# Value products summed by sixteen accumulating array transposes on TensorE, without VectorE's fold

**Profile.** One profiled execution on the slowest core, in us unless ns is written; L12 is line 12 of the kernel. 1 busy time (PEld: TensorE's weight loads), 2 busy tenths in 40 slices (PEclk: granted clock), 3 DMA queues, 4 the chain that ended last, 5 costly groups with the idle time before them and its releaser, 6 DMA issues.

```text
span 582.7 us, 15258 instructions; the slowest of 8 cores (572.3 to 582.7 us)
## 1 busy us (share of the span) xinstructions
PE 481.1 (83%) x6648; PEld 324.1 (56%) x6648; DVE 404.8 (69%) x925; ACT 290.7 (50%) x566; POOL 65.3 (11%) x60
## 2 busy tenths in 40 slices
PE   5747869867796979796858868799989999989987
PEld 3423435542353545365546656677867677767764
DVE  4843444789963844755555615769998789799985
ACT  3768999850465587542314012033157877931120
POOL 8120000010156345100000000000000000000000
PEclk9957999996799999895755679699999999999999
DMA  8563000068005001021111100000000000000001
GB/s 232 161 134 88 2 1 2 2 156 169 2 9 105 2 3 12 19 32 23 22 24 23 21 3 3 4 3 1 0 1 0 2 0 2 0 1 1 1 1 36
DMA packets 34015, 18.98 MB, mean 33 GB/s; under 512 B 19164, under 2 KB 32668, under 8 KB 33244
## 3 DMA queue, kind: packets, MB, share of 16 engines
q1 hardware_dynamic: 33948, 18.00, 13.7%
HBM read 11.18 MB, written 6.72 MB: 31 GB/s over the span
## 4 chain that ended last, share of the span: by engine, by line
PE 39%; DVE 27%; ACT 16%; issue 8%; DMA 8%; SPq 1%; POOL 1%; DVEq 0%; ACTq 0%; POOLq 0%
PE ps L906 6%; PE ps L1161 4%; DVE bands L1124 4%; PE ps L1191 3%; PE ps L456 3%; PE ps L486 3%; DMA bands<-q_out 3%; DVE arena L800 3%; DVE bands L1114 2%; ACT L242 2%; ACT arena L502 2%; PE ps L1171 2%; PE ps L347 2%; ACT arena L511 2%; ACT arena L509 2%
## 5 line engine op out<-in xcount | busy, mean ns | idle before, releaser
L456 PE MATMUL ps<-bands 128*128 128x256 bf16 (+1 forms) x256 | 46.6, 278 | 27.4 <-ACT arena L502 11.9
L1161 PE MATMUL ps<-bands,const_sb 128*128 128x256 f32 x256 | 63.9, 405 | 2.6 <-DVE bands L1114 2.6
L1161 PEld LDWEIGHTS ps<-bands,const_sb 128*128 128x128 f32 x256 | 51.5, 204 | 12.2 <-DVE bands L1114 4.4
L511 ACT ACTIVATE arena<-ps,eps 128x512 f32<-128x512 f32 x64 | 42.0, 685 | 25.1 <-PE ps L456 24.9
L906 PE MATMUL ps<-arena,bands 32*32 32x16 f32 (+1 forms) x1984 | 36.4, 211 | 19.2 <-issue 13.6
L456 PEld LDWEIGHTS ps<-bands 128*128 128x128 bf16 x256 | 18.1, 100 | 56.5 <-ACT arena L502 22.2
L906 PEld LDWEIGHTS ps<-arena,bands 32*32 32x32 f32 x1984 | 29.7, 134 | 34.1 <-issue 26.3
L822 POOL TENSOR_TENSOR arena<-arena 128x512 f32<-128x512 f32 x32 | 40.4, 1285 | 66.1 <-PE ps L486 38.0
L800 DVE TENSOR_REDUCE arena<-ps 128x2 f32<-128x512 f32 x64 | 41.0, 684 | 6.0 <-PE ps L753 5.6
L1114 DVE TENSOR_TENSOR bands<-arena,ps 128x2048 f32<-128x2048 f32 x16 | 35.8, 2278 | 2.3 <-PE ps L1153 2.3
L636 DVE TENSOR_TENSOR arena<-arena,const_sb 128x1024 f32<-128x1024 f32 x16 | 19.8, 1251 | 25.1 <-ACT arena L509 25.0
(11 more groups left out here) (268 smaller groups left out, 960.9 us busy)
## 6 DMA issues: line engine op xcount, KB each, us to landing
bands<-q_out SPq DMA_DIRECT2D x8, 384.0 KB, 5.2
w_sb<-weights_dram SPq DMA_DIRECT2D x1, 2284.0 KB, 14.4
q_out<-arena SPq DMA_DIRECT2D x8, 192.0 KB, 2.6
bands<-k_out SPq DMA_DIRECT2D x4, 384.0 KB, 5.3
q_out<-arena SPq DMA_DIRECT2D x8, 128.0 KB, 2.7
const_sb<-consts_dram SPq DMA_DIRECT2D x1, 768.0 KB, 7.8
k_out<-arena SPq DMA_DIRECT2D x4, 192.0 KB, 3.3
const_sb<-consts_dram SPq DMA_DIRECT2D x1, 592.0 KB, 7.2
```

The lines of the kernel that those rows point to most:

```text
L456: ins = pe.matmul(ps[:, BANK, t * SEQ:(t + 1) * SEQ - lo], KX[:, hk, t * P:(t + 1) * P], QX[:, h, lo:SEQ], start=True, stop=True)
L511: act.activation(PR[:, n % RING, 0:width], scores, ACT.Exp, scale=scale, bias=ZERO)\
L1161: ins = e.matmul(half(t), K("ident"), products[t][:, d * SEQ:(d + 1) * SEQ], start=(k == 0 and d == 0), stop=(d == HD - 1), skip_group_che ...
```

**Timings so far.**

| | before |
|---|---|
| time, median of 3 | 586.08 us (582.1 to 586.5) |
| profiled execution, span of the slowest core | 582.7 us (cores 572.3 to 582.7) |
| TensorE busy, whole span | 481.1 us (83%) |
| VectorE busy, whole span | 404.8 us (69%) |
| ScalarE busy, whole span | 290.7 us (50%) |
| from 380 us to the end (203 us): TensorE, VectorE, ScalarE busy | 187.83, 177.79, 94.99 us |
| granted TensorE clock in every 20 us stretch from 380 us on | 1.00 |

**Computes.**

```python
def _L1_ffn_ref(x, ...):                      # H = 16 heads, HD = 8, E = 8 experts, D = 128
    h = _rmsnorm(x, gamma1)
    q = (h @ Wq + bq).reshape(b, t, H, HD)
    kv = ((h @ Wdown + bdown) @ Wup + bup).reshape(b, t, H, 2 * HD)
    k, v = jnp.split(kv, 2, axis=-1)
    att = jnp.einsum('bthd,btgd->bthg', q, k) / np.sqrt(HD)
    att = jax.nn.softmax(att, axis=-1)
    out = jnp.einsum('bthg,btgd->bthd', att, v).reshape(b, t, D)
    x = x + (out @ Wo + bo)
    h2 = _rmsnorm(x, gamma2)
    gate = jax.nn.softmax(h2 @ Wg + bg, axis=-1)
    combined = jnp.einsum('btd,edf,bte->btf', h2, We, gate)
    return x + combined
```

**Modification.** The folds are dropped (HALVED is empty), and the product of a token tile is handed over as soon as it is written. TensorE takes all sixteen blocks, in two steps of eight, as matmuls with `is_transpose=True` that accumulate in PSUM. The four expert blocks of a token tile in g1 and the x tiles of g2 get the same flag; the expert blocks of g2 stay plain matmuls. VectorE's ORDER string is cut by the sixteen steps that the folds took, in the part of the g layers; its diff is left out here.

```diff
--- before.py
+++ after.py
@@ -47,7 +47,7 @@
 RING = 8
 GATED_ON_DVE = (0, 1, 2, 3)
 SCORES_ON_PE = (0, 1)
-HALVED = (0, 1)
+HALVED = ()
 EXP_HEADS = 4
 
 
...
@@ -1163,13 +1163,13 @@
                     ins.then_inc(sem(L + "summed"), 1)
                     for t in range(TT):
                         sums = HEADS // 2 if t in HALVED else HEADS
-                        for g in range(0, sums, 4):
+                        for g in range(0, sums, sums // 2):
                             yield 23.5 + t
                             if g == 0:
                                 e.wait_ge(*after(L + "weighted", t + 1))
-                            for n in range(g, g + 4):
+                            for n in range(g, g + sums // 2):
                                 ins = e.matmul(half(1)[:, t * P:(t + 1) * P], products[t][:, n * P:(n + 1) * P], K("ident"),
-                                               start=(t == 0 and n == 0), stop=(n == sums - 1), skip_group_check=True)
+                                               start=(t == 0 and n == 0), stop=(n == sums - 1), is_transpose=True, skip_group_check=True)
                     ins.then_inc(sem(L + "heads_t"), 1)
                     yield 28
                     e.wait_ge(*after(L + "y"))
@@ -1198,13 +1198,15 @@
                             if L == "g2_":
                                 if t == 0:
                                     e.wait_ge(*after("g2_sum"))
-                                e.matmul(token_tile, x[:, t * P:(t + 1) * P], K("ident"), start=(t == 0), stop=False, skip_group_check=True)
+                                e.matmul(token_tile, x[:, t * P:(t + 1) * P], K("ident"), start=(t == 0), stop=False, is_transpose=True,
+                                         skip_group_check=True)
                             for n in range(4):
                                 block, other = gated[:, 2 * t, n, :], K("ident")
                                 if L == "g2_":
-                                    block, other = other, block
-                                ins = e.matmul(token_tile, block, other, start=(L == "g1_" and t == 0 and n == 0), stop=(n == 3),
-                                               skip_group_check=True)
+                                    ins = e.matmul(token_tile, other, block, start=False, stop=(n == 3), skip_group_check=True)
+                                else:
+                                    ins = e.matmul(token_tile, block, other, start=(t == 0 and n == 0), stop=(n == 3),
+                                                   is_transpose=True, skip_group_check=True)
                     ins.then_inc(sem(L + "mixed"), 1)
                 if eng == "act":
                     yield from act_norm_twice(e, 0, L + "n0_", L + "n1_", 1e-6, EPS56)
```

More of the change, by code:

```diff
@@ L110 @@
         "12122322323202021111111112311021311101101313133330313002003000132230130222222220232222220312212100201031"
[L111 to L114, removed]
+        "13113333103013333313333321013312130312222222113201100210322031322203302033203332233113111311223132032301"
+        "30000002002220303223023010202113013131313131303102010012132112222221202212300021012111320333033333233013"
+        "02221321130200031000030133313311022223233310121210302101121030130202232202312002121313101313303131312312"
+        "12222221123223333333323323233"),
     pool=("2100011223330011220000131003001112121122223323323333"),
```

**Effect.** The kernel now needs 1.1% less time.

The changed kernel takes 577.23 us (median of 4 runs, 574.91 to 579.23) where the kernel before takes 585.08 us (median of 4, 582.1 to 586.5). The two medians lie 7.9 us apart. The measured ratio is 0.9894, 95% interval 0.9856 to 0.9933: 6.2 us less, with an interval of 3.9 to 8.4 us. Medians and ratios in this text leave out executions that fell in the chip's slower state. The profiled execution's own time is 578.5 us and its span 576.7 us, against a span of 582.7 us before.

A forecast was written before the change was run, and what follows sets the result against it. TensorE and VectorE, both near full in the g layers, were taken to bound the kernel alternately. Folds 8.7 us plus mixing 2 us gave 10.7 us, less 1 to 2 us: 9 us off, so 577 us, range 570 to 583 us.

The forecast's parts named there:

- Sixteen transposes cost TensorE what eight products did: In the g layers' value sums: a transpose leaves one record, a product two, so TensorE still spends 1.8 us per tile.
- The way to the other side: Transposes exceed 0.11 us or lose clock: 0.11 us more on all 256 adds 28 us, about 603 us; slower chance 0.08.
- a transpose of 477 ns in an earlier layer: Late transposes up to 477 ns against 273, cited as a sign that the granted clock may fall during a run.
- 8.7 us of folds on the chain of waits: From 380 us to the end, VectorE's folds hold 4.3% of the chain of waits; removing them takes off 8.7 us.
- TensorE would end more of the waits once the folds were gone: In the g layers, TensorE, already 92% busy, and the issue order limit the gain: 1 to 2 us taken off.
- 2 us from the mixing products: Mixing transposes in g1 save 3.6 us, g2's x tiles 0.9 us; about 2 us of these 4.5 us on the chain.

**Why the prediction was right in its number, and what its sum missed.**

The main cause: VectorE no longer folds. With that alone (mixing left as it was) the kernel took 579.2 us against 582.5 us, ratio 0.9939, and the late stage, from the last small product of the layer before g1 to the end, took 186.5 us where it took 189.5 us. The whole change brings that stage to 185.3 us. So the folds alone are 3.0 us of its 4.2 us. The mixing transposes alone gave 0.5 us at full clock and 1.2 us once the folds were gone. The folds were worth something because VectorE was full: between 520 and 560 us it was busy 39.9 of 40 us, and in the changed kernel, 3 us earlier, 36.6 of 40 us.

**Sixteen transposes cost TensorE what eight products did: right.** The line that sums the value products kept 256 records, 273 ns each against 277, at 0.109 us from one to the next, and 31.4 us of busy time against 32.2. So a transpose is twice as fast here as a product of the same shape: one record of 0.11 us in place of two. The Trainium skill, "TensorE: Matmul & The Clock Gate", section Terms, calls transpose mode 4x faster for FP32. The trace does not agree for these blocks of 128x128, and the measured factor of two stands.

**The way to the other side, a slower step or a lost clock during transposes, did not happen.** The granted clock was 1.00 through 32 transposes in a row, which took 3.66 us where 32 product records took 3.73 us, and in every stretch of 20 us from 380 to 560 us. The prediction took a transpose of 477 ns in an earlier layer, against 273, for a hint of this. It was none: the two longest transposes there (474 and 477 ns) lie in stretches where the granted clock already stood at 0.50 before they started (132 to 136.6 us, 264 to 274 us). The Trainium skill, same page, Part 4 (PE-mode transpose), says that the full clock does not engage for transpose mode, as it does not count as TensorE being busy in the same way. Here the clock stayed full across 32 of them with products before and after; what a longer run would do is not shown.

The clock did matter on the other side. With the mixing products alone made transposes, which only shortens TensorE's work, five of eight cores lost clock in the profiled execution and took 190.6 us for the late stage, where the other three took 189.0 us. The kernel took 583.7 us where the one before took 582.5 us, a ratio of 1.0022 whose interval (0.9998 to 1.0046) still holds no change.

**8.7 us of folds on the chain of waits, nearly all of which would come through: wrong.** This is the step that failed. The sum was 8.7 us of folds and 2 us of mixing, less 1 to 2 us. Of the 8.7 us, 7.6 lie in the late stage, and 3.0 us came out.

- In its first part (mostly g1, 62.1 us) two folds of the chain, 2.3 us, gave 0.3 us. TensorE stood beside VectorE: with half of the products that sum the scores left out, the changed kernel gained there (61.0 to 59.7 us), the kernel before hardly (62.1 to 61.9 us).
- The middle part (the layer h between g1 and g2) has two folds but none on its chain, and took 57 us in both kernels. With h's gelu and its eight table loads left out of both, the gap between the kernels grew there from 0.1 to 1.1 us, and over the whole stage from 4.2 to 5.0 us, so ScalarE hid 0.8 us.
- In the last part (mostly g2, 70.4 us) 7.6% of the chain, 5.3 us, were folds, and 2.7 us came out. After the change the chain ran through TensorE for 33.4 us in place of 16.3 us: the products on TensorE were the next limit, close behind. With half of the value transposes left out as well this part gained another 0.9 us. The score sums stand on 18% of the chain, but the run that halved them lost clock, so how much they hold back is not shown.

**TensorE would end more of the waits once the folds were gone: right in direction, sized far too small.** The prediction allowed 1 to 2 us for all that is lost; 4.6 us of the 7.6 were lost for the folds alone. TensorE was not the limit before: with the folds in place and 14 us of value sums taken off TensorE the late stage took 188.7 us at full clock, 0.8 us less.

**2 us from the mixing products: too high.** 3.7 us of TensorE's busy time went (8.6 to 4.9 us) in g1, and eight more records of g2's x tiles. 0.5 us came out alone, 1.2 us after the folds were gone.

So 577 us met 577.23 us, and that was in part luck. The sum was 9 us less than 586.1 us; the measured ratio gives 6.2 us less, with an interval that ends at 8.4 us, and 4.2 us of them are found in the late stage, where the prediction had put nearly all. The ratio of 0.9894 is just over 1% faster, and its interval reaches to both sides of that line. About 1.9 us of the difference between the two profiled spans lie ahead of the stage, where cores differ by up to 10 us among themselves. Whether two folds that stood there, 1.2 us of them on the chain, have a part in it was not separated.

**What to carry to other kernels.**

Do not take the share of a line on the chain of waits for what its removal gives. Here 7.6 us of folds gave 3.0 us, with TensorE busy 36.6 of 40 us where VectorE was full. Ask which engine comes next, and look part by part, since the part without a fold on its chain gave nothing. Before taking work off an engine that is not the limit, look at its granted clock: here less work on TensorE alone went with a lost clock on five and six of eight cores, in one profiled execution each, and brought no gain in the whole time. And find a point from which all cores run in step. From there the cores of one trace agreed within 0.3 us, where whole times of the kernel before spread from 580.5 to 584.5 us.

**What was not expected of the hardware.**

- Array transposes of f32 blocks of 128x128 accumulate in PSUM as products do, sixteen to a token tile, at 0.109 us each (24 in a row in 2.62 us).
- With eight transposes per tile behind the fold, a fall of the clock after two waits of TensorE, 1.5 and 1.0 us, with two short products between them (clock 0.66 in the 5 us that followed), on six of eight cores that did the same work, and not on two. Such falls in the first part cost 0.9 to 1.7 us in three kernels, each against the cores of the same execution that kept their clock. What decides between the cores is not shown.
- Leaving out half of the products that sum the scores made the late stage longer, 192.8 against 189.5 us in the kernel before, with the granted clock at 0.91 in the h layers where it had been 1.00. On one core that fall came after TensorE had waited 3.3 us for VectorE.
